# Gated mixture layer on one core: the second FFN product from f16 high and low parts turned by a DMA

**Profile.** One profiled execution on the slowest core, in us unless ns is written; L12 is line 12 of the kernel. 1 busy time (PEld: TensorE's weight loads), 2 busy tenths in 40 slices (PEclk: granted clock), 3 DMA queues, 4 the chain that ended last, 5 costly groups with the idle time before them and its releaser, 6 DMA issues.

```text
span 2748.8 us, 49206 instructions
## 1 busy us (share of the span) xinstructions
PE 2621.1 (95%) x18350; PEld 1585.4 (58%) x18350; DVE 2291.4 (83%) x5243; ACT 1273.0 (46%) x1821; POOL 382.5 (14%) x595
## 2 busy tenths in 40 slices
PE   5799999869999999999999999999999999999996
PEld 4788888734555555555555555555555555555554
DVE  6678888758888888888888888888888888888884
ACT  1688888644343434434343443434343443434341
POOL 2124433100110101011010101011010101001010
PEclk9899999979999999999999999999999999999998
DMA  9985555536656565666656565665656566665642
GB/s 296 364 290 157 154 153 153 155 73 142 134 135 146 123 154 123 150 127 146 139 130 152 119 152 128 149 130 139 141 129 154 122 148 131 145 138 132 149 95 44
DMA packets 736703, 408.19 MB, mean 149 GB/s; under 512 B 678702, under 2 KB 678702, under 8 KB 736376
## 3 DMA queue, kind: packets, MB, share of 16 engines
q1 hardware_dynamic: 720072, 342.59, 53.3%
q10 hardware_dynamic: 10672, 41.94, 3.8%
q0 software_dynamic: 5760, 20.97, 3.4%
HBM read 146.38 MB, written 93.39 MB: 87 GB/s over the span
## 4 chain that ended last, share of the span: by engine, by line
PE 82%; DVE 8%; DMA 3%; issue 3%; ACT 2%; POOL 1%; DVEq 0%; ACTq 0%; SPq 0%; POOLq 0%
PE ps L950 20%; PE ps L953 19%; PE ps L952 19%; PE ps L959 4%; PE ps L960 4%; PE ps L961 4%; DMA agg_rows<-xn,e_idx 2%; PE ps L979 2%; PE ps L871 2%; DVE stats L1117 1%; PE ps L1005 1%; PE ps L887 1%; DVE mreg L1177 1%; PE ps L989 1%; PE ps L991 1%
## 5 line engine op out<-in xcount | busy, mean ns | idle before, releaser
L950 PE MATMUL ps<-w_hi,zreg 128*128 128x512 f16 x1264 | 482.5, 382 | 1.2 <-DMA zreg<-greg 1.2
L952 PE MATMUL ps<-w_lo,zreg 128*128 128x512 f16 x1264 | 480.6, 380 | 0.0
L953 PE MATMUL ps<-w_hi,zreg 128*128 128x512 f16 x1264 | 480.6, 380 | 0.0
L952 PE MATMUL ps<-mreg,zreg 128*128 128x512 f16 x1264 | 479.1, 379 | 0.0
L953 PE MATMUL ps<-mreg,zreg 128*128 128x512 f16 x1264 | 479.1, 379 | 0.0
L950 PE MATMUL ps<-mreg,zreg 128*128 128x512 f16 x1264 | 479.0, 379 | 0.0
L753 ACT ACTIVATE greg<-greg,sc 128x1024 f16<-128x1024 f32 x79 | 90.7, 1148 | 435.5 <-DVE greg L1405 435.5
L594 POOL TENSOR_TENSOR phi<-phi,z 128x1024 f32<-128x1024 f32 x79 | 151.3, 1915 | 854.0 <-DVE z L1394 854.0
L724 ACT ACTIVATE xn<-zreg,mv 128x1024 f32<-128x1024 f32 x79 | 98.0, 1241 | 331.4 <-POOL mv L590 331.4
L762 ACT ACTIVATE exb<-exb 128x73 f32<-128x73 f32 x79 | 21.0, 266 | 478.1 <-DVE exb L1322 478.1
L950 PEld LDWEIGHTS ps<-w_hi,zreg 128*128 128x128 f16 x1264 | 123.6, 98 | 157.3 <-issue 21.7
(11 more groups left out here) (267 smaller groups left out, 5529.0 us busy)
## 6 DMA issues: line engine op xcount, KB each, us to landing
xreg<-in_x_dram SPq DMA_DIRECT2D x156, 512.0 KB, 4.2
greg<-agg_rows SPq DMA_DIRECT2D x78, 512.0 KB, 5.1
out_dram<-zreg SPq DMA_DIRECT2D x78, 512.0 KB, 3.5
agg_rows<-zreg ACTq DMA_DIRECT2D x10, 2048.0 KB, 15.0
agg_rows<-zreg ACTq DMA_DIRECT2D x16, 1024.0 KB, 5.4
zreg<-in_L_gnn_W_dram SPq DMA_DIRECT2D x1, 4096.0 KB, 14.0
agg_rows<-zreg ACTq DMA_DIRECT2D x1, 4096.0 KB, 13.9
zreg<-in_L_mix_Wo_dram SPq DMA_DIRECT2D x2, 1536.0 KB, 9.6
```

What stands on the lines that cost most here:

```text
L950: pe.matmul(bank(4 + h), lhs[:, c, :], u_hi[:, c, cols], start=(quarter == 0 and c == 0), stop=False)
L952: pe.matmul(bank(4 + h), lhs[:, c, :], u_lo[:, c, cols], start=False, stop=False)
L953: mm = pe.matmul(bank(4 + h), lhs[:, C + c, :], u_hi[:, c, cols], start=False, stop=(quarter == 3 and c == C - 1))
```

**Starting point.**

| what | value |
|---|---|
| profiled execution | 2751.19 us, span 2748.8 us |
| TensorE busy (matmuls) | 2621.1 us, 95% of the span |
| VectorE busy | 2291.4 us, 83% |
| ScalarE busy | 1273.0 us, 46% |
| GpSimd busy | 382.5 us, 14% |
| 1400 to 2100 us (pass 2) | TensorE 700.00, VectorE 612.42, ScalarE 287.39 us busy; granted clock 1.00; DMA share 0.61 |
| 400 to 480 us (pass 1) | TensorE 74.68, VectorE 65.94, ScalarE 66.07 us busy; granted clock 1.00 |
| one tile of pass 2 | 26.84 us (start of its seventh mix part at 1500.31 us and at 1527.15 us) |

**Reference program.**

```python
xn = _layernorm(x)
x = x + _L0_gnn_ref(xn, edge_index, W, b) + _L0_mix_ref(xn[None], Wq, Wk, Wv, Wo)[0]
...
flat = _layernorm(x)                      # FFN
shared = _swiglu(flat @ w_in.T) @ w_out.T
...                                       # w_se: weight of each of 8 experts, two of them not zero
h = _swiglu(flat @ w1.T)                  # 32 wide
for e in range(NUM_EXPERTS):
    routed = routed + h * w_se[:, e:e + 1] @ w2[e].T
x = x + shared + routed
```

**Modification.** The hidden values go into one f32 tile `hall` (eight experts, then the shared part). ScalarE writes its scaled f16 high parts to `hst`, between the two halves of its ELU; VectorE writes the low parts; one more transposing DMA turns the five blocks of 128 into `hT`. TensorE multiplies seven pairs of a block and a row block of `wf` for each half, one mix part later in its order than before. The result is scaled back as it is added. The row blocks of `wf` are made in the first tiles of pass 1: nine strided loads, a maximum on VectorE, four blocks of work on GpSimd (`stage_w2`), and four transposing DMAs. Six jobs leave the setup. Pass 1 is written out where it had loops.

```diff
-        w2_hi = sb("w2_hi", [P, NGRP, D], F32R)
-        w2_lo = sb("w2_lo", [P, NGRP, D], F32R)
-        wo3 = sb("wo3", [3 * HID, D], F32R)
-        hwT_hi = sb("hwT_hi", [P, NGRP, P], F32R)
-        hwT_lo = sb("hwT_lo", [P, NGRP, P], F32R)
-        sh3T = sb("sh3T", [3 * HID, P], F32R)
+        wf = sb("wf", [P, 7, D], F16)
+        hT = sb("hT", [P, 5, P], F16)
+        hst = sb("hst", [P, 5 * P], F16)
+        hall = sb("hall", [P, HK + HID])
+        hs = hall[:, NEXP * HID:]
...
-        JOBS = ([("w", c, h) for c in range(C) for h in range(2)] + [("fin", c, 0) for c in range(C)]
-                + [("wo", 0, h) for h in range(2)] + [("w2", g, h) for g in range(NGRP) for h in range(2)])
+        JOBS = ([("w", c, h) for c in range(C) for h in range(2)] + [("fin", c, 0) for c in range(C)])
...
+                if t.base == W2_LOAD:
+                    sp.wait_ge(job_done, 2 * C)
+                    for e in range(NEXP):
+                        sp.dma_start(w2cat[:, :, e * HID:(e + 1) * HID], w2[e].rearrange("(n p) h -> p n h", p=P))\
+                          .then_inc(w2_loaded, 16)
+                    sp.dma_start(w2cat[:, :, NEXP * HID:], w_out.rearrange("(n p) h -> p n h", p=P))\
+                      .then_inc(w2_loaded, 16)
+                if 0 <= t.base - W2_FROM - 6 < 4:
+                    k = t.base - W2_FROM - 6
+                    r = slice(2 * k, min(2 * k + 2, 7))
+                    sp.wait_ge(w2_staged, k + 1)
+                    sp.dma_start_transpose(wf[:, r, :].rearrange("p r (n m) -> p (r n) m", m=P),
+                                           staging[k % 3][:, 0:(r.stop - r.start) * D]).then_inc(wf_loaded, 16)
...
+                if o.within(NT):
+                    wait(sp, ffn_done, count_of(o - 1, 2, 2))
+                    sp.wait_ge(h_lo, count_of(o, 1, 1))
+                    sp.dma_start_transpose(hT[:, :, :], hst[:, :]).then_inc(hT_loaded, 16)
...
+            def stage_w2(k):
+                a, b = [staging[k % 3][:, j * D:(j + 1) * D].rearrange("p (n m) -> p n m", m=P) for j in range(2)]
+                w = w2cat
+                if k == 0:
+                    pool.wait_ge(w2_dve, W2_SCALE)
+                    pool.tensor_scalar(w, w, s_2, None, ALU.mult).then_inc(w2_hi, 1)
+                    pool.wait_ge(w2_hi, 1)
+                    pool.tensor_copy(a, w[:, :, 0:P])
+                    o = pool.tensor_copy(b, w[:, :, P:2 * P])
+                elif k == 1:
+                    pool.wait_ge(w2_staged, 1)
+                    for j, lo in enumerate((a, b)):
+                        hi = staging[0][:, j * D:(j + 1) * D].rearrange("p (n m) -> p n m", m=P)
+                        o = pool.tensor_tensor(lo, w[:, :, j * P:(j + 1) * P], hi, ALU.subtract)
+                elif k == 2:
+                    pool.tensor_copy(a[:, :, 0:HID], w[:, :, 2 * P:HK])
+                    pool.tensor_copy(a[:, :, HID:P], w[:, :, 0:P - HID])
+                    o = pool.tensor_copy(b, w[:, :, P - HID:2 * P - HID])
+                else:
+                    pool.wait_ge(wf_loaded, 16)
+                    pool.memset(a[:, :, 3 * HID:], 0.0)
+                    pool.tensor_copy(a[:, :, 0:2 * HID], w[:, :, 2 * P - HID:HK]).then_inc(w2_hi, 1)
+                    pool.wait_ge(w2_hi, 2)
+                    o = pool.tensor_tensor(a[:, :, 2 * HID:3 * HID], w[:, :, 2 * P:HK], a[:, :, HID:2 * HID],
+                                           ALU.subtract)
+                o.then_inc(w2_staged, 1)
+
             def step(t):
                 if (t + 2).within(NT):
                     rstd1(t + 2)
+                if 0 <= t.base - W2_FROM - 5 < 4:
+                    stage_w2(t.base - W2_FROM - 5)
...
-                    for h in range(2):
-
-                        act.wait_ge(q_done, count_of(n, 2, h + 1))
-                        e = phi[:, h * HALF:(h + 1) * HALF]
-                        act.activation(e, bank(2 + h), ACT.Relu, scale=q_ninv).then_inc(q_chain, 1)
-                        act.wait_ge(q_chain, count_of(n, 4, 2 * h + 1))
-                        act.activation(e, e, ACT.Exp, scale=-1.0).then_inc(q_chain, 1)
-                        act.wait_ge(q_chain, count_of(n, 4, 2 * h + 2))
-                        act.activation(e, e, ACT.Copy, bias=-1.0).then_inc(qexp_done, 1)
+                    elu(n, 0)
                 if o.within(NT):
-                    act.wait_ge(h_turned, count_of(o, 1, 1))
-                    wait(act, ffn_done, count_of(t - 3, 2, 2))
-                    act.activation(hwT_hi[:, :, :].rearrange("p c n -> p (c n)"), ps[:, 0, 0:2 * P], ACT.Copy)\
+                    act.wait_ge(gate_chain, count_of(o, GATE_N, GATE_N))
+                    wait(act, hT_loaded, count_of(o, 16, 0))
+                    act.activation(hst[:, 0:HK], hall[:, 0:HK], ACT.Copy, scale=s_h).then_inc(h_hi, 1)
+                    act.activation(hst[:, 2 * HK:2 * HK + HID], hall[:, NEXP * HID:HK], ACT.Copy, scale=s_h)\
                        .then_inc(h_hi, 1)
-                    act.activation(sh3T[:, :], ps[0:3 * HID, 0, 2 * P:3 * P], ACT.Copy).then_inc(h_hi, 1)
+                if n.within(NT):
+                    elu(n, 1)
...
+                if now:
+                    for k in range(3, 6):
+                        mix(t, k)
                 if last:
-                    pe.wait_ge(gate_chain, count_of(o, GATE_N, GATE_N))
-                    for g in range(NGRP):
-                        pe.transpose(ps[:, 0, g * P:(g + 1) * P],
-                                     hw[:, g * EPG:(g + 1) * EPG, :].rearrange("p e h -> p (e h)"), ident[:, :])
-                    pe.matmul(ps[0:3 * HID, 0, 2 * P:3 * P], sh3[:, :].bitcast(F32), ident[:, :],
-                              start=True, stop=True).then_inc(h_turned, 1)
-                if now:
-                    mix(t, 3)
-                    mix(t, 4)
-                if last:
-                    pe.wait_ge(h_hi, count_of(o, 2, 2))
-                    pe.wait_ge(h_lo, count_of(o, 1, 1))
+                    if t.base == 2:
+                        pe.wait_ge(wf_loaded, 16 * 4)
+                    pe.wait_ge(hT_loaded, count_of(o, 16, 16))
                     wait(pe, out_ready, count_of(t - 3, 2, 2))
                     for h in range(2):
                         cols = slice(h * HALF, (h + 1) * HALF)
-                        for g in range(NGRP):
-                            thrice(bank(6 + h), hwT_hi[:, g, :], hwT_lo[:, g, :], w2_hi[:, g, cols],
-                                   w2_lo[:, g, cols], g == 0, False)
-                        pe.matmul(bank(6 + h), sh3T[:, :], wo3[:, cols], start=False, stop=True)\
-                          .then_inc(ffn_done, 1)
-                if now:
-                    mix(t, 5)
+                        for k, r in FFN_PARTS:
+                            rows = slice(0, FFN_LAST if k == 4 else P)
+                            mm = pe.matmul(bank(6 + h), hT[rows, k, :], wf[rows, r, cols], start=(r == 0),
+                                           stop=(k == 4))
+                        mm.then_inc(ffn_done, 1)
...
-                wait(dve, h_turned, count_of(p - 1, 1, 1))
-                do(dve.tensor_tensor(hw[:, :, :], hs[:, None, HID:].to_broadcast([P, NEXP, HID]),
+                wait(dve, h_hi, count_of(p - 1, 2, 2))
+                do(dve.tensor_tensor(hall[:, 0:NEXP * HID].rearrange("p (e h) -> p e h", e=NEXP),
+                                     hs[:, None, HID:].to_broadcast([P, NEXP, HID]),
                                      rank[:, :, None].to_broadcast([P, NEXP, HID]), ALU.mult))
-                do(dve.tensor_copy(sh3[:, 0:HID], hs[:, 0:HID]))
-                do(dve.tensor_tensor(sh3[:, HID:2 * HID], hs[:, 0:HID], sh3[:, 0:HID].bitcast(F32), ALU.subtract))
-                do(dve.tensor_copy(sh3[:, 2 * HID:], hs[:, 0:HID]))
...
+                if last:
+                    dve.wait_ge(h_hi, count_of(o, 2, 2))
+                    dve.scalar_tensor_tensor(hst[:, HK:2 * HK], hall[:, 0:HK], s_h, hst[:, 0:HK], ALU.mult,
+                                             ALU.subtract).then_inc(h_lo, 1)
...
-                if last:
-                    dve.wait_ge(h_hi, count_of(o, 2, 2))
-                    dve.tensor_tensor(hwT_lo[:, :, :].rearrange("p c n -> p (c n)"), ps[:, 0, 0:2 * P],
-                                      hwT_hi[:, :, :].rearrange("p c n -> p (c n)").bitcast(F32), ALU.subtract)\
-                       .then_inc(h_lo, 1)
...
-                        dve.tensor_tensor(x_, bank(6 + h), x_, ALU.add).then_inc(out_ready, 1)
+                        dve.scalar_tensor_tensor(x_, bank(6 + h), o_inv, x_, ALU.mult, ALU.add).then_inc(out_ready, 1)
```

More of the change, by code:

```diff
@@ L92, in gps_layer @@
     assert NGRP == 2 and HID == 32 and NEXP == 8
+    HK = (NEXP + 1) * HID
+    FFN_PARTS = ((0, 0), (0, 2), (1, 1), (1, 3), (2, 4), (3, 5), (4, 6))
+    FFN_LAST = 3 * HID
     G_ROWS = (NT + 1) * P
@@ L98, in gps_layer @@
     P1_A = (NT - P1_FIRST - RING * ET - 4) // RING
```

(86 more changed lines are left out.)

**Outcome.** New time over old: 1.0099, so slower.

The changed kernel takes 2777.72 us (median of 4 runs, 2776.37 to 2785.36) against 2751.84 us of the kernel before in the same measurement: a ratio of 1.0099, 95% interval 1.0087 to 1.0111. It is 26 us slower.

A forecast was written before the change was run, and what follows sets the result against it. VectorE's round of 26.4 us a tile was to set the pace in pass 2: 2752 us, less 33 in pass 2, plus 8 net for pass 1 and setup, gives 2727 us, range 2696 to 2748 us.

The forecast's parts named there:

- Pass 1: Pass 1: strided weight loads ahead of the loads of x and GpSimd's staging add 16 us, net +8 with the setup.
- the setup: Before pass 1: the setup loses six jobs, from 92.69 us on, some 8 us.
- 33 us were expected to be won: Pass 2: the tile falls from 26.84 to 26.4 us, 0.42 us by 79 tiles, 33 us.
- TensorE's share: Pass 2, TensorE: 0.44 us a tile from transposes and turning product, some 0.3 from f16 products; 58 us over 79 tiles.
- VectorE's round: Pass 2, VectorE: its round becomes 26.2 + 0.5 - 0.28 = 26.4 us a tile and sets the pace.
- ScalarE's copies: Pass 2, between ScalarE's two ELU halves: the scaled copies lengthen VectorE's wait for the second half by 0.5 us.
- the credit for the low part: Pass 2, VectorE: the low part, moved ahead of the wait for ScalarE, takes 0.28 us off the round.
- The DMA: Pass 2: the added transposing DMA has slack, as its consumer moved one eighth of the mix later.
- GpSimd's four blocks: Pass 1, GpSimd: four blocks of staging, some 8 us each.
- The other side: ScalarE's new wait and VectorE's in sequence, round stays 26.84 us, pass 1 loses 20 us: 2772 us; chance of slower 0.07.
- the margin of 0.42 us a tile: Pass 2: the gain of VectorE's 26.4 us round over the old tile of 26.84 us, put at 0.42 us.

**Why the prediction was wrong.**

**The main cause.** The kernel is 26 us slower, where 25 us less was forecast, for two reasons. Pass 1 costs 27 us more than before, of which the setup gives back 11; and pass 2, where 33 us were expected to be won, loses 10.9, because VectorE's own round, with ScalarE in it, became longer than TensorE's work had been. With the two high-part copies of ScalarE and VectorE's waits for them left out, and nothing else, the tile of pass 2 fell from 26.98 to 26.35 us and the kernel from 2778 to 2728.69 us, below the 2750.55 us of the kernel before; pass 2 alone was then 37.5 us shorter than before the change.

**TensorE's share was right and worth nothing.** The prediction took 0.44 us a tile for the transposes and 0.3 us for the products from TensorE. The transposes went, the fourteen products fell to 3.04 us, and in 700 us of pass 2 TensorE is busy for 682 us instead of 700. The saving turned into waiting.

**That VectorE's round would set the pace was right; its size was the step that failed.** The prediction took VectorE's round before, 26.2 us, added 0.5 us for ScalarE's copies between the ELU's halves and took off 0.28 us for the low part that moved: 26.4 us. Measured are 26.98 us. Of the 0.56 us between them 0.28 are the credit for the low part, 0.15 the size of the copies and 0.12 a term that was missing. Counted from VectorE's first operation on the second half of the mix (1505.59 us before, 1500.49 us after), in one tile of each, the marks of the two traces are (us):

| mark on VectorE or ScalarE | before | after | later by |
|---|---|---|---|
| ELU, first half begins (ScalarE) | 5.97 | 5.98 | 0.01 |
| ELU, second half begins (ScalarE) | 7.87 | 8.52 | 0.65 |
| VectorE takes the second half | 9.90 | 10.55 | 0.65 |
| GpSimd's product begins, released by z | 13.74 | 14.39 | 0.65 |
| bias operation ends | 16.19 | 16.84 | 0.65 |
| x is added to the output | 22.89 | 23.53 | 0.64 |
| gate begins | 24.09 | 24.85 | 0.76 |
| next round could begin | 26.20 | 26.98 | 0.78 |

The copies cost 0.65 us of start time and not 0.5. They were sized by the pair that they replace, whose rows were 0.36 and 0.26 us; 288 columns and 32 columns took 0.52 and 0.30 us. In the kernel before nothing stood between the last step of the first half and the first of the second:

```profile
1512.92 0.63 ACT L739 ACTIVATE phi<-phi 128x512 f32<-128x512 f32 x1
1513.46 0.67 ACT L735 ACTIVATE phi<-ps,sc 128x512 f32<-128x512 f32 x1
```

**The 0.28 us of the low part were counted as a gain and are none.** The old low part stood behind the reciprocal of z, which releases GpSimd's 1.9 us product. VectorE's bias operation, with two inputs in SBUF, follows the end of that product, and not its own start: it ends 0.54 us after it before the change and 0.55 us after it now, and 0.54 to 0.56 us in all six kernels. With less work ahead of it, it only lasted longer, 1.92 instead of 1.56 us. The rows, three of the kernel before and two of the kernel after:

```profile
1519.16 0.36 DVE L1397 TENSOR_TENSOR hwT_lo<-ps,hwT_hi 128x256 fp32r<-128x256 f32 x1
1519.33 1.91 POOL L594 TENSOR_TENSOR phi<-phi,z 128x1024 f32<-128x1024 f32 x1 [10.03 <-DVE z L1394]
1520.22 1.56 DVE L1304 SCALAR_TENSOR_TENSOR zreg<-wkb,rowsum,zreg 128x512 f32<-128x512 f32 x1
...
1514.88 1.90 POOL L620 TENSOR_TENSOR phi<-phi,z 128x1024 f32<-128x1024 f32 x1 [10.67 <-DVE z L1428]
1515.41 1.92 DVE L1336 SCALAR_TENSOR_TENSOR zreg<-wkb,rowsum,zreg 128x512 f32<-128x512 f32 x1
```

With a VectorE copy of 361 ns put back at that place the kernel took 2775.47 us, no more than without it. The Trainium skill states in "SBUF — State Buffer", section "Who interferes with whom", that a VectorE instruction with two SBUF inputs contends with a GpSimd instruction that reads SBUF, and that the port pair they share is locked by one of them at a time. By that rule the trace agrees in the main, with 0.75 us for the same operation alone and 1.92 us beside the product. It doesn't agree to the end: an operation that only began when the product was over would end 0.75 us after it and not 0.55, and no run here shows where the 0.2 us go.

**A term was missing.** The addition of x to the output now also scales. From PSUM, the form with the scale takes 744 ns instead of 681, twice a tile: the 0.12 us in the table's last but one mark.

**The DMA had less slack than was said, but didn't matter.** It was said to have slack as its consumer moved later. TensorE does wait for it, by the rows 0.7 us a tile. With one more eighth of the mix ahead of the consumer, the wait went over to other DMAs, the round stayed at 26.98 us and the kernel took 2773.23 us. TensorE waits because it has slack against VectorE; its place in the order only sets which DMA it meets.

**Pass 1.** It was put at +16 and is +27 us; the setup at -8 and is -11. The nine strided loads blocked the queue of the x loads for 22.4 us, and VectorE waited 16.25 us in one piece. Before the change eight such loads had taken 15.55 us to issue, in the setup, where the trace names nothing that waited for them (a mean of 1.94 us and a median of 0.98 us each); in pass 1 the eight took 21.82 us (2.73 and 1.49 us). Issued one for each tile they took 0.65 to 1.83 us each, and with this and the staging eight tiles later the kernel took 2759.11 us. GpSimd's four blocks were put at 8 us each; the first took 8.2 (6.12 for the scaling of 2304 columns alone), the others 4.2, 2.2 and 1.6 us. But the loads of x stood behind them: their queue waited 9.3 us for the first block and then issued transposes of 6.18 and 7.62 us between two loads, and the staging as a whole set pass 1 back by 13 us.

**The other side** was named: ScalarE's wait and VectorE's in sequence, the round at 26.84 us, 20 us lost in pass 1, 2772 us. That is nearly what came, and its chance of 0.07 was far too small: the margin of 0.42 us a tile rested on a credit of 0.28 us and a size of 0.5 us that were not held against what releases the next mark.

**What to carry to other kernels.**

When an engine is relieved, add up the round of the next one as a list of marks, each tied to what releases it, and count a removed operation only if the marks behind it move; here an operation of 361 ns in the shadow of GpSimd's product was free, and its removal brought nothing. New work must go where its engine idles: here ScalarE idled 6.05 us before its high part of y (`greg`), and the copies were put where VectorE was already waiting for it by 0.35 us (another place for them was not tried). Small loads that move out of the setup are spread between the loads that the loop lives on, and what waits for another engine, as the transposes did here for GpSimd, holds every load behind it in the same queue.

**What the runs showed of the hardware.**

- The bias operation (128x512 f32, two SBUF inputs) takes 0.75 us alone and 1.56 or 1.92 us beside GpSimd's product, and ends 0.54 to 0.56 us after the product in all six kernels, whatever starts ahead of it.
- A strided load of 1024 runs of 128 bytes took 0.65 to 1.83 us to issue when spread, and 0.58 to 8.96 us (mean 2.73, median 1.49) when eight stood in a row, at the same DMA share of 1.05.
- In pass 1 of the changed kernel, TensorE's granted clock was 1.00 from 102 to 108 us with matmuls busy throughout, and 0.50 (1.2 of 2.4 GHz) from 114 to 126 us, in which no matmul ran; it was 0.64 from 126 to 132 us, as they began again, and 1.00 from 132 to 138 us. With the loads spread and the staging later it was 1.00 from 120 to 150 us, with 29.13 of 30 us busy.
- GpSimd took 6.12 us for a scaling of 128x2304 f32 in place, and 1.04 us for a cast of 128x1024 f32 to f16.
